# Dealing attention units among passes and reordering the ends of passes, the first gap and the weight preparation in a feed-forward, attention, feed-forward kernel

## What was changed

`UNITS_TO` holds the running count of attention units at the end of each pass. With the change pass 5 has 38 units instead of 40, pass 6 keeps 38, pass 7 has 36 instead of 34, pass 12 has 38 instead of 39, pass 13 has 38 instead of 39, and pass 14 has 36 instead of 34. In a pass's last step, the high and low parts of the early subs are made behind those of the gated block instead of ahead of them. In the first gap the query and key projection of block 0 stands ahead of the transpose of block 2. At the start ScalarE splits the first tile ahead of the second up weight. The transfer of the third cut of W2 is issued by ScalarE in step 2 of pass 0 instead of by SyncE behind its fifth pair of weights. GpSimd makes the roots of blocks 0 to 2 among its splits of the value weights, and that of tile 1 behind the split of the output weights.

```diff
-UNITS_TO = (0, 37, 73, 110, 144, 184, 222, 256, 294, 331, 368, 400, 439, 478, 512)
+UNITS_TO = (0, 37, 73, 110, 144, 182, 220, 256, 294, 331, 368, 400, 438, 476, 512)
...
                 if j == 4:
-                    load_w2(2)
                     sp.dma_start(hada[:], hadamard).then_inc(s_hada, 16)
...
                 transpose_sub(1)
-                transpose_sub(2)
                 pe.wait_ge(s_wattn, 2)
                 query_key(0)
+                transpose_sub(2)
                 query_key(1)
...
             up_high(0, 0, 0, False)
-            up_high(1, 0, 1, False)
             for k in range(KT):
                 split_high(xt[0][:, 0, k, :], gu[:, k, :], "x", 0, k)
+            up_high(1, 0, 1, False)
...
                     nc.scalar.activation(hidden_0(n)[0], gated[:, u, :], ACT.Copy).then_inc(s_hid_hi, 1)
+                if n == 2:
+                    act.dma_start(tok[:, :, W2_CUTS[2]], w2t[:, :, W2_CUTS[2]].rearrange("a p n -> p a n")).then_inc(s_w2[2], 16)
...
                         exp(g)
-                    if n == HT - 1 and after < NP and after not in LATE:
-                        for g in early_subs(after):
-                            sub_high(g)
                     if n == HT - 1 and after == NP - 1:
                         for s in range(2):
                             block_high("o", s, (after + 1) % 2)
                     act.wait_ge(s_h, n0 + n + 1)
                     act.wait_ge(s_down_done, n0 + n - 1)
                     nc.scalar.activation(hidden(u)[0], gated[:, u, :], ACT.Copy).then_inc(s_hid_hi, 1)
+                    if n == HT - 1 and after < NP and after not in LATE:
+                        for g in early_subs(after):
+                            sub_high(g)
...
             for m in range(4):
-                if m == O:
-                    for g in new_subs(1):
-                        inverse_root(("q", g))
-                if m == O:
-                    inverse_root(("x", 1))
                 for k in range(KT):
+                    if m == V and k > 0:
+                        inverse_root(("q", new_subs(1)[k - 1]))
                     pool.wait_ge(s_w_hi, 2 * m + k // 2 + 1)
...
-            for key in GROUPS[GROUP["x", 1] + 1:]:
+            for key in GROUPS[GROUP["x", 1]:]:
                 inverse_root(key)
...
                     unit(min(count, 1))
-                    if n == HT - 1 and next_x:
-                        for g in early:
-                            sub_low(g)
                     if n == HT - 1 and after == NP - 1:
                         for s in range(2):
                             block_low("o", s, (after + 1) % 2)
@@
                     nc.vector.tensor_tensor(low, gated[:, u, :], high.bitcast(FP32), ALU.subtract).then_inc(s_hid_lo, 1)
                     unit(count - min(count, 1))
+                    if n == HT - 1 and next_x:
+                        for g in early:
+                            sub_low(g)
                     beside(n)
```

## The computation

```python
def ffn(x, W1, W2, W3):                 # x: layernormed
    hidden = silu(x @ W1.T) * (x @ W3.T)
    hidden = fwht(hidden)               # Walsh-Hadamard over the 2048, / sqrt(2048)
    return hidden @ W2.T

def attn(x, wq, wk, wv, wo, inv_freq):
    q, k, v = ((x @ w.T).reshape(b, s, 16, 32) for w in (wq, wk, wv))
    q, k = apply_rope(q, inv_freq), apply_rope(k, inv_freq)
    weights = softmax(einsum('bshd,bstd->bsht', q, k) / sqrt(32))
    return einsum('bsht,bstd->bshd', weights, v).reshape(b, s, 512) @ wo.T

x = x + 0.5 * ffn(layernorm(x), W1, W2, W3)
x = x + attn(layernorm(x), wq, wk, wv, wo, inv_freq)
x = x + 0.5 * ffn(layernorm(x), W1, W2, W3)
```

## The kernel as it stood

| | before |
|---|---|
| time, median of 3 runs | 2525.55 us (2523.2 to 2525.61) |
| profiled execution, its own time | 2525.75 us |
| its span | 2524.0 us |
| TensorE matmul, busy | 2507.1 us (99%) |
| VectorE, busy | 2029.9 us (80%) |
| ScalarE, busy | 528.4 us (21%) |
| GpSimd, busy | 63.4 us (3%) |
| mean granted TensorE clock | 0.999 |
| chain that ended last | PE 85%, DVE 13%, issue 1%, DMA 1%, ACT 1% |

### Profiler output for the unedited kernel

One profiled execution on the slowest core, in us unless ns is written; L12 is line 12 of the kernel. 1 busy time (PEld: TensorE's weight loads), 2 busy tenths in 40 slices (PEclk: granted clock), 3 DMA queues, 4 the chain that ended last, 5 costly groups with the idle time before them and its releaser, 6 DMA issues.

```text
span 2524.0 us, 30105 instructions
## 1 busy us (share of the span) xinstructions
PE 2507.1 (99%) x11223; PEld 2074.0 (82%) x11223; DVE 2029.9 (80%) x2588; ACT 528.4 (21%) x810; POOL 63.4 (3%) x111
## 2 busy tenths in 40 slices
PE   9999999999999999999999999999999999999999
PEld 7888888888888887888888888888888888888887
DVE  8568988699786997978869889698886988978711
ACT  3332212222121121122211222122221212212211
POOL 0030000000000000000000000000000000000000
PEclk9999999999999999999999999999999999999999
DMA  9655545256452553524625446354562445535354
GB/s 333 248 196 185 205 151 186 89 200 211 170 193 76 193 200 140 216 100 183 209 92 216 167 175 209 124 205 153 200 206 76 186 166 205 187 116 200 131 220 165
DMA packets 112403, 446.89 MB, mean 177 GB/s; under 512 B 11200, under 2 KB 36032, under 8 KB 79040
## 3 DMA queue, kind: packets, MB, share of 16 engines
q1 hardware_dynamic: 84144, 421.70, 45.8%
q10 hardware_dynamic: 28176, 24.13, 3.1%
HBM read 402.79 MB, written 33.55 MB: 173 GB/s over the span
## 4 chain that ended last, share of the span: by engine, by line
PE 85%; DVE 13%; issue 1%; DMA 1%; ACT 1%; SPq 0%; DVEq 0%; ACTq 0%
PE gu L584 18%; PE gu L586 18%; PE gu L585 18%; PE acc L619 7%; PE acc L615 7%; PE acc L616 7%; DVE prod L1260 2%; PE acc L584 2%; PE acc L586 2%; PE acc L585 2%; DVE scores L1272 2%; DVE mixed L1274 2%; DVE prod L1265 2%; DVE hid L1537 1%; DVE gated L1527 1%
## 5 line engine op out<-in xcount | busy, mean ns | idle before, releaser
L584 PE MATMUL gu<-xt,w_up 128*128 128x512 f32 x2048 | 798.6, 390 | 2.4 <-issue 1.3
L586 PE MATMUL gu<-xt,w_up 128*128 128x512 f32 x2048 | 796.9, 389 | 0.0
L585 PE MATMUL gu<-xt,w_up 128*128 128x512 f32 x2048 | 796.7, 389 | 0.0
L584 PEld LDWEIGHTS gu<-xt,w_up 128*128 128x128 f32 x2048 | 384.5, 188 | 83.0 <-issue 3.3
L585 PEld LDWEIGHTS gu<-xt,w_up 128*128 128x128 f32 x2048 | 384.5, 188 | 80.1
L586 PEld LDWEIGHTS gu<-xt,w_up 128*128 128x128 f32 x2048 | 384.4, 188 | 79.9
L1527 DVE TENSOR_TENSOR gated<-gated,gu 128x512 f32<-128x512 f32 x240 | 163.3, 681 | 276.4 <-ACT gated L1030 276.1
L1030 ACT ACTIVATE gated<-gu 128x512 f32<-128x512 f32 x240 | 143.6, 599 | 1088.3 <-PE gu L586 1082.2
L615 PE MATMUL acc<-w_down,hid 128*128 128x512 f32 x896 | 349.5, 390 | 0.0
L616 PE MATMUL acc<-w_down,hid 128*128 128x512 f32 x896 | 348.7, 389 | 0.0
L1260 DVE TENSOR_TENSOR prod<-tok 128x1024 f32<-128x1024 f32 x256 | 309.3, 1219 | 1.1
(11 more groups left out here) (141 smaller groups left out, 1960.2 us busy)
## 6 DMA issues: line engine op xcount, KB each, us to landing
w_up<-up_pairs SPq DMA_DIRECT2D x240, 1024.0 KB, 4.8
w_down<-down_pairs SPq DMA_DIRECT2D x240, 512.0 KB, 3.4
up_pairs<-w_up SPq DMA_DIRECT2D x16, 1024.0 KB, 4.9
xt<-tok ACTq DMA_DIRECT2D x144, 64.0 KB, 4.0
prod<-up_raw SPq DMA_DIRECT2D x16, 512.0 KB, 5.8
down_pairs<-w_attn SPq DMA_DIRECT2D x4, 2048.0 KB, 18.1
out<-x ACTq DMA_DIRECT2D x7, 1024.0 KB, 6.1
x<-x ACTq DMA_DIRECT2D x6, 1024.0 KB, 7.4
```

The source lines that it names most:

```text
L584: nc.tensor.matmul(o, w_hi, m_hi, start=first, stop=False)
L585: nc.tensor.matmul(o, w_hi, m_lo, start=False, stop=False)
L586: return nc.tensor.matmul(o, w_lo, m_hi, start=False, stop=last)
```

## On the chip

The edit hardly moved the run time (-0.24%).

| | before | changed |
|---|---|---|
| time, median | 2525.55 us | 2519.57 us (2517.25 to 2520.76) |
| ratio to before, 95% interval | | 0.9976 (0.9968 to 0.9983) |
| profiled span | 2524.0 us | 2517.8 us |
| TensorE matmul, busy | 2507.1 us | 2504.8 us |
| VectorE, busy | 2029.9 us | 2027.5 us |

The change gained 6.0 us where 10.6 were forecast. These are the main waits of TensorE over the whole span of the changed kernel (us in total, times, longest us).

What follows compares the result with a forecast made beforehand. TensorE, busy nearly all of the span, was taken to set the end. Gains of 6.0 + 1.2 + 2.0 + 1.6 = 10.8 us led to a predicted 2515 us, range 2511 to 2520.5.

Steps and rivals of the forecast that it cites:

- Pass 5: End of pass 5: two attention units fewer and early blocks' parts moved remove TensorE's pause and low clock, 6.0 us.
- Passes 9 and 12: Pauses of passes 9 and 12, about 1.2 and 0.8 us, shrink by 0.4 and 0.8 us.
- The feared pause of pass 7: Pass 7, given two units more, may end late, and up to 1 us of the gain comes back.
- The start: Pass 0: W2's third cut earlier on another queue and the first tile split earlier give 2.0 us back.
- The first gap: First gap: TensorE's pauses of 0.8 and 0.8 us both fall to the new order, 1.6 us gained.
- TensorE's idle time, some 17 us: Whole span: the change can win only what TensorE loses in pauses and at a lower clock, some 17 us.

## Afterwards

### Why the time fell inside the predicted range and where the steps missed

The kernel went from 2525.55 to 2519.57 us, 6.0 us less (ratio 0.9976), 4.6 us short of the 2515 us named. It lies inside the forecast range of 2511 to 2520.5 us by 0.9 us, and in part by luck: one step came out with the wrong sign and another loss was not foreseen, and the range was just wide enough for both. The main cause of the gain is the new deal of attention units, which lets pass 5 end without a pause: in the trace 7.4 us. That edit alone gave 2517.86 us, so by the medians the other edits together added nothing to it. The main cause of the shortfall is the new order of TensorE in the first gap: with the old order put back alone the kernel took 2516.0 us.

**Pass 5, forecast 6.0 us, came to 7.4: right in kind, too small.** VectorE was late for the gated block there (it came to the gate 3.5 us after ScalarE had done its half), TensorE stood for 3.6 us and then ran at a granted clock of 0.50 (1.2 GHz instead of 2.4) through its 12 last matmuls. With only the deal changed, TensorE ran through at 1.00, and that kernel took 2517.86 us. The pause and the clock gave 6.5 us. What the sum left out is 0.9 us inside the pass itself: short delays from its middle on that do not show as idle time in the modelled matmul rows, but do in the starts of the same matmuls (the changed kernel is 1.39 us behind the one before as the pass begins, and only 0.54 us behind just before the pause). The forecast also counted on the high and low parts of the early blocks (those transposed beside the pass's last step), made behind the gated block's instead of ahead of them. Pass 5 did not need that: with their move taken back, no pause came back there.

**Passes 9 and 12, forecast 1.2 us, came to 1.5.** Pass 12 had one unit less and gave 1.1, pass 9 gave 0.4 by the parts' move.

**The feared pause of pass 7, up to 1 us, came to 0.1.** With the deal alone it cost 0.5 us; the early blocks' parts behind the gated block made most of that good.

**The start, forecast 2.0 us, came to 1.6 from the transfer.** With the transfer of W2's third cut on SyncE again the way from the first up matmul to the first Hadamard product took 46.33 us as before, against 44.73 us in the changed kernel. The forecast argued from a wait of ScalarE of 5.4 us behind that transfer, which was a misreading: the wait of 5.4 us is that for the first up weights of the launch, and the one ahead of step 7 was 3.59 us. The rest, a gain by splitting the first tile earlier, did not reach the time. The first up matmul started at 11.73 us against 11.57, since the first tile's transposes themselves began at 8.12 instead of 7.43 us in that execution; from those transposes on the way was shorter, 3.62 us against 4.14. An earlier start was not kept, however: with GpSimd's roots put back the first up matmul came at 10.96 us, TensorE then paused 0.8 us ahead of step 6, for whose weights ScalarE had waited 3.16 us, and the first Hadamard product started at 56.53 us, against 56.46 in the changed kernel. No run takes the earlier split back alone.

**The first gap, forecast to gain 1.6 us, lost 2.3: the step that failed.** It was said that both pauses of 0.8 us fall to the new order. The first, ahead of block 2's transpose, did (0.95 us). The second, ahead of the third projection, which waits for the first rope, grew from 0.8 to 2.5 us and took the clock to 0.50 behind it, 3.3 us in all. The forecast followed TensorE's order and left out VectorE's: VectorE's program has the low part of block 2, then the statistics of tile 1, then the first rope. With block 2's transpose behind 24 matmuls VectorE stood for 5.25 us at that low part, and everything behind it moved. With the old order alone put back the second pause vanished, since the roots' new place had already cleared it: GpSimd's split of the output weights started at 162.02 us and ended ahead of the rope's last four operations, which then took 0.42 us each.

That second pause of the kernel before was thus misread as one of order; it was contention. Two of the rope's operations took 1.38 and 1.51 us while GpSimd split weights, and with the roots at their former places (and TensorE's new order) three took 1.48 us, the pause grew to 5.8 us and the kernel to 2523.74 us. With TensorE in its old order and the roots at their new places there is no such pause. The Trainium skill, in "SBUF — State Buffer", sections "Who interferes with whom" and "Terms", states that a VectorE instruction with two SBUF inputs contends with a GpSimd instruction that reads SBUF, and that the loser fully blocks. The traces agree: each slow operation ended 0.27 to 0.29 us behind the end of a GpSimd instruction and grew by about 1.0 to 1.1 us, where one of the four GpSimd splits took about 1.3 (5.22 us for four), and the rope's products, which have one input in PSUM, stayed at 0.7 us beside a split.

**The gaps behind passes 1, 8 and 10, not in the forecast, cost 1.8 us.** There one new block is not early: its sum, norm and transpose come in the gap. The early block's low part (0.68 us) used to run while VectorE waited for ScalarE's high part of the gated block. Now it comes behind the gated block and delays the sums, and the transpose waits 0.7 to 0.8 us where it waited 0.2. With the parts ahead again these waits were 0.2 us once more, and that kernel was 0.9 us better in the trace, 2518.37 us by its median.

The forecast also took TensorE's idle time, some 17 us, as all that pauses and low clock cost. Matmuls at the low clock count as busy, so their cost stands outside these 17 us; and of the idle time 1.9 us lie ahead of the first matmul and 3.3 us behind the last. No term of the sum rested on this.

The sum with the sizes measured in the trace: -7.4 for pass 5, -1.5 for passes 9 and 12, -1.6 at the start with 0.2 of a later first matmul, +2.3 in the first gap, +1.8 in three gaps, is -6.2 us, the last matmul's 6.19.

### What to carry to other kernels

When an instruction is moved on one engine, follow what each other engine has *next in its own program* and whether that now waits: here a transpose that nobody needed early was at the head of VectorE's queue, and moving it back by 24 matmuls moved a rope that was needed. On an engine that is busy throughout, look for the longest pause first, as it may cost once more in the clock behind it, and give away work of the engine that was late for it. Where two orders are changed at once, as TensorE's and GpSimd's here, try each alone: the roots' new place was worth 4.5 us beside TensorE's new order, which cost 3.5.

### What the runs showed of the hardware that was not expected

A pause of 2.5 us on TensorE was enough to bring the granted clock down: behind it seven 512-column matmuls started in 3 us at 0.50, and the clock was at 0.94 over the next 3 us. A pause of 0.8 us at the same place, in the kernel before, left it at 1.00. A pause of 5.8 us there was followed by 0.50 in two stretches of 3 us each.

An issue of a 64 KB transfer held SyncE for 4.64 to 4.69 us when it came right behind a transfer of 1408 KB on the same queue, and 0.78 us without that; ScalarE's issue of the large transfer took 0.44 us:

```profile
30.41 0.44 ACTq L987 DMA_DIRECT2D tok<-w2t  x1
```
